# Attention 2: values from the rope projection's latents by an identity matmul, on eight cores

## The chip, the cores and the metric

The kernel runs on the 8 cores of one Trainium2 chip. Each core has 8 of the 64 sequences and a copy of the weights; the cores don't exchange data. The time is the device time of the slowest core in microseconds.

## The reference, cut to what matters

An image and a text sequence are joined (144 tokens of width 256), then come a first attention, a second attention with compressed keys and values, and a mixture of experts. The second attention is the part at hand. Keys and values share one latent of 32 numbers per token, and the values are a projection of that latent:

```python
ckv = x @ Wkva
kv_latent, k_rope = (ckv[:, :, :R], ckv[:, :, R:])      # R = 32
kv = (kv_latent @ Wkvb).reshape(b, t, H, NOPE).transpose(0, 2, 1, 3)
k = jnp.concatenate([kv, _rope(k_rope)], axis=-1)
v = jnp.concatenate([kv, jnp.zeros_like(k_rope)], axis=-1)
```

The kernel absorbs Wkvb into the query and output weights, so that its "values" are the latents themselves, 32 columns per token.

## The kernel before

Each engine has its own instruction stream, written out by hand, and semaphores order them. A "set" is one sequence of 144 tokens; each stage works through 8 sets. Features lie on the partitions and tokens along the free dimension. Attention 1 is a loop over s = 0..7, and its last two turns already hold the preparation of attention 2's sets 0 and 1. Attention 2 is a second loop over s, in which turn s computes the scores of set s and prepares set n = s + 1; the experts follow.

The names that matter, by engine, in the order in which a turn of attention 2's loop has them:

- TensorE: project_rope(n) (line 818) makes the rotary part of the queries in four groups, and in a fifth group, with the weights wkva (twice [latent, rope key] side by side), the latents and the rope key, with features on the partitions. weigh and weigh_rem finish set s-1. Then scores(0), project_nope(n) (line 800), scores 1 to 3, scores_rem, project_v(n) (line 827), project_out(s-1) (line 937), turn_max (line 870), the transposed scores (lines 879 to 885), the statistics of set s+2 (lines 787 and 793), and the weighing of the first pair (line 909).
- VectorE: turn(n) shuffles raw, nope_low(n) (line 980) writes the low part of the query, split_max (lines 1024, 1026), v_out(n) (line 1005) copies the values out of PSUM, residual (line 1045), rms_norm (line 972) writes xr for set s+2.
- ScalarE: two casts of the stack (line 1100), rope_raw(n) (lines 1081, 1082) copies the rope projection from PSUM to raw, the inverse sums, two casts more, nope_high(n) (lines 1073, 1076), the exponentials, and in turns 1 to 5 the splitting of expert weights (lines 1518, 1519).
- GpSimd: times_cos, divide, add_tiles, layer_norm (line 1150, the tile b_x), rope_low (line 1161), add_squares.
- SP issues the DMAs. stack(n) gathers the query of set n from four sources into one tile with 16 DMAs of 72 KB (line 756). The order is nope high, roped high, nope low, roped low. The first four wait for nope_high(n); the cast at line 1100 waits for all 16.

project_v writes into PSUM bank 4, in which project_nope's result lies until nope_low has read it; that is why it waits for nope_low. xr, which project_v reads, has one buffer, and so has raw. The values have two.

Of the kernel before, what the change touches and what calls it, by code (L numbers as in the profile page):

```python
# [14 lines left out]
P = 128  # L15
# [4 lines left out]
DT = D // P  # L20
HEADS, GROUPS, HPG = 16, 4, 4
# [22 lines left out]
def need(engine, semaphore, value):  # L44


    if isinstance(value, int) and value <= 0:
        return
    engine.wait_ge(semaphore, value)
# [613 lines left out]
def attention2(nc, ctx, sem, dram, ps, h, x2, shared, embed_sem, first_sem, raw_weights, seqs):  # L663
# [23 lines left out]
    raw = sb("b_raw", [P, RT, T])  # L687
# [5 lines left out]
    wkva = sb("b_wkva", [P, DT, P])  # L693
# [20 lines left out]
    xr = sb("b_xr", [P, DT, T])  # L714
# [107 lines left out]
    def project_v(pe, n):  # L822

        pe.wait_ge(sem["qnl"], n + 1)
        for i, first in enumerate((0, REM)):
            for k in range(DT):
                mm = pe.matmul(ps[:, 4, i * LAT:(i + 1) * LAT], xr[:, k, first:first + P], wkva[:, k, 0:LAT],  # L827
                               start=(k == 0), stop=(k == DT - 1))
        mm.then_inc(sem["v"], 1)

    def scores(pe, s, p, G):
# [133 lines left out]
    def rms_norm(dve, n):  # L965

        dve.wait_ge(sem["ir"], n + 1)
        dve.tensor_tensor(both[:], rstd[:], inv_rms[:], ALU.mult).then_inc(sem["both"], 1)
        dve.wait_ge(sem["both"], n + 1)
        need(dve, sem["v"], n)  # L970
        for t in range(DT):
            last = dve.scalar_tensor_tensor(out=xr[:, t, :], in0=xc[n % 2][:, t, :], scalar=w_ln[:, t:t + 1], in1=both[:],  # L972
                                            op0=ALU.mult, op1=ALU.mult)
        last.then_inc(sem["xr"], 1)
# [103 lines left out]
    def rope_raw(act, n):  # L1078

        act.wait_ge(sem["qr"], n + 1)  # L1080
        act.activation(raw[:, 0:3, :], ps[:, 4, 0:3 * T].rearrange("p (g j) -> p g j", g=3), ACT.Copy)
        act.activation(raw[:, 3:5, :], ps[:, 5, 0:2 * T].rearrange("p (g j) -> p g j", g=2), ACT.Copy).then_inc(sem["raw"], 1)  # L1082

# [91 lines left out]
    def prepare(dve):  # L1175
# [11 lines left out]
    stage.absorb_query, stage.absorb_value = absorb_query, absorb_value  # L1187
    stage.var, stage.project_nope, stage.project_rope, stage.project_v, stage.scores = (
        var, project_nope, project_rope, project_v, scores)
    stage.turn_max, stage.scores_t, stage.scores_t_rem, stage.weigh, stage.weigh_rem = (  # L1190
        turn_max, scores_t, scores_t_rem, weigh, weigh_rem)
    stage.project_out, stage.keep_query, stage.keep_value, stage.centre, stage.rms_terms, stage.rms_norm = (
        project_out, keep_query, keep_value, centre, rms_terms, rms_norm)
    stage.nope_low, stage.turn, stage.rotate, stage.v_out, stage.maxima = (
        nope_low, turn, rotate, v_out, maxima)
    stage.scores_rem, stage.maxima_rem, stage.cast_rem = scores_rem, maxima_rem, cast_rem
    stage.split_max, stage.weighed_out, stage.weighed_rem_out, stage.residual, stage.square = (
        split_max, weighed_out, weighed_rem_out, residual, square)
    stage.inv_std, stage.inv_mean_square, stage.nope_high, stage.rope_raw, stage.rope_short = (
        inv_std, inv_mean_square, nope_high, rope_raw, rope_short)  # L1200
    stage.rope_high, stage.cast, stage.max_rows, stage.exps, stage.exps_rem = (
        rope_high, cast, max_rows, exps, exps_rem)
# [1128 lines left out]
```

## Time and profile before

| | us |
|---|---|
| median of 3 runs | 453.53 |
| lowest, highest | 451.66, 454.42 |
| profiled execution | 454.89 |
| its span, slowest core (4) | 453.0 |
| fastest core's span (1) | 441.5 |
| TensorE busy, its weight loads | 396.9 (88%), 316.6 (70%) |
| VectorE, ScalarE, GpSimd busy | 247.1 (55%), 226.7 (50%), 158.6 (35%) |

The span runs from a core's first instruction to its last. The loop of attention 2 takes about 165 us of it, the experts the last 120. "PEld" in the rows is TensorE's weight load and "PE" the matmul behind it; a float32 matmul of the program has two records of each. SP's DMA issues are its queue's own rows, marked SPq. A number in brackets behind a row is the engine's idle time before it, with what released it.

### The profile page before, as it was taken

To read this page: it belongs to the slowest core of one execution; us is meant where nothing else is said; L and a number is where in the kernel's file an instruction comes from. 1 tells how busy PE (TensorE), PEld (TensorE's weight loads), DVE (VectorE), ACT (ScalarE), POOL (GpSimd) and SP (SyncE) were. 2 spreads that over 40 slices of the span, in tenths; PEclk is the share of its full clock that TensorE was granted. 3 is DMA by queue.
4 is the path that set the end of the run, shared out by engine and by line. 5 is a ranking of instruction groups with operands and counts; after the bars stand their busy time and mean duration, and the time that the engine had idled before them with its cause. 6 is when DMAs were issued, how large, how long until landed. Compare 5 with 4: busy or idle time off the path is not lost.

```text
span 453.0 us, 10014 instructions; the slowest of 8 cores (441.5 to 453.0 us)
## 1 busy us (share of the span) xinstructions
PE 396.9 (88%) x3808; PEld 316.6 (70%) x3808; DVE 247.1 (55%) x687; ACT 226.7 (50%) x513; POOL 158.6 (35%) x182
## 2 busy tenths in 40 slices
PE   4195599999989859899999999999799999999997
PEld 3083365666667525878778777878578888898886
DVE  5143557887777592737557474836363443544323
ACT  1033446755664524666667685766735453343221
POOL 3136324544333330515252432324342533343221
PEclk9677879999989865999999999999999999999999
DMA  7938761364344102033523334131200000000101
GB/s 166 236 121 195 141 119 51 85 119 84 73 82 102 32 22 58 21 89 105 141 73 111 80 98 99 56 93 41 67 1 1 2 0 1 35 1 0 37 0 36
DMA packets 26495, 32.56 MB, mean 72 GB/s; under 512 B 6268, under 2 KB 19740, under 8 KB 26448
## 3 DMA queue, kind: packets, MB, share of 16 engines
q1 hardware_dynamic: 25296, 31.07, 28.4%
q0 software_dynamic: 1152, 0.85, 1.3%
q8 instruction: 31, 0.51, 0.5%
q14 instruction: 16, 0.13, 0.1%
HBM read 18.54 MB, written 4.72 MB: 51 GB/s over the span
## 4 chain that ended last, share of the span: by engine, by line
PE 48%; DVE 18%; issue 11%; ACT 10%; DMA 6%; POOL 5%; SPq 2%; DVEq 0%; POOLq 0%; ACTq 0%
PE psum L1369 11%; PE psum L1394 6%; PE psum L937 3%; PE psum L386 3%; DMA a_spill<-a_part 3%; DVE a_nmax L446 3%; PE psum L388 3%; DMA h<-in_txt 2%; PE psum L401 2%; POOL b_roped_lo L1161 2%; PE psum L827 2%; ACT b_stack_b L1100 2%; PE psum L1379 2%; PE psum L372 2%; DVE m_up L1412 1%
## 5 line engine op out<-in xcount | busy, mean ns | idle before, releaser
L1369 PE MATMUL psum<-m_xn,m_up 128*128 128x384 f32 x324 | 61.6, 339 | 0.0
L1369 PEld LDWEIGHTS psum<-m_xn,m_up 128*128 128x128 f32 x324 | 56.2, 188 | 1.1 <-issue 0.8
L1564 POOL TENSOR_TENSOR m_hidden<-m_hidden,m_hidden 128x384 fp32r<-128x384 f32 x26 | 26.4, 1015 | 65.2 <-ACT m_hidden L1543 65.2
L1543 ACT ACTIVATE m_hidden<-m_hidden 128x384 fp32r<-128x384 f32 x26 | 13.7, 526 | 53.1 <-PE psum L1394 42.1
L1477 DVE TENSOR_TENSOR m_gated<-psum,m_silu 128x384 f32<-128x384 f32 x23 | 12.8, 558 | 44.3 <-PE psum L1369 28.6
L1155 POOL TENSOR_TENSOR b_with_cos<-b_raw,b_rope_cos 128x720 f32<-128x720 f32 x8 | 13.7, 1713 | 63.0 <-ACT b_raw L1082 63.0
L1394 PE MATMUL psum<-m_hidden,m_down 128*128 128x384 f32 x156 | 33.6, 352 | 0.0
L1394 PEld LDWEIGHTS psum<-m_hidden,m_down 128*128 128x128 f32 x156 | 26.0, 188 | 4.2 <-issue 4.0
L446 DVE TENSOR_REDUCE a_nmax<-psum 128x4 f32<-128x576 f32 x32 | 24.0, 752 | 6.5 <-PE psum L343 6.2
L545 ACT ACTIVATE a_prob<-psum 128x576 f32<-128x576 f32 x32 | 20.9, 652 | 11.3 <-PE psum L376 10.9
L1172 POOL TENSOR_TENSOR b_ot<-b_ouz,b_rz 128x576 f32<-128x576 f32 x8 | 14.8, 1844 | 24.4 <-ACT b_rz L1133 24.4
L309 PE MATMUL psum<-a_xn,a_wqk 128*128 128x144 f32 x128 | 21.8, 323 | 1.4 <-DVE a_xn L416 1.4
L1116 ACT ACTIVATE b_prob<-psum 128x512 f32<-128x512 f32 x32 | 18.9, 590 | 7.4 <-PE psum L885 7.4
L1010 DVE TENSOR_REDUCE b_nmax<-psum 128x4 f32<-128x512 f32 x32 | 21.1, 680 | 2.1 <-PE psum L845 2.1
L372 PE MATMUL psum<-a_stacks 128*128 128x144 bf16 x128 | 15.0, 246 | 7.3 <-DVE a_stacks L472 6.6
L339 PE MATMUL psum<-a_stacks 96*128 96x144 bf16 x128 | 15.1, 247 | 7.1 <-DMA a_stacks<-a_spill 3.7
L587 POOL TENSOR_TENSOR a_rest<-a_qk,a_part 128x288 f32<-128x288 f32 x16 | 11.7, 734 | 26.3 <-ACT a_part L525 26.2
L309 PEld LDWEIGHTS psum<-a_xn,a_wqk 128*128 128x128 f32 x128 | 19.3, 217 | 2.2 <-DVE a_xn L416 1.7
L818 PE MATMUL psum<-b_xr,b_wq_rope 128*128 128x144 f32 x128 | 18.5, 299 | 2.1 <-DVE b_xr L972 2.1
L386 PE MATMUL psum<-a_probrem,a_vrem 128*128 128x144 f32 x64 | 20.1, 403 | 0.1
L818 PEld LDWEIGHTS psum<-b_xr,b_wq_rope 128*128 128x128 f32 x128 | 16.9, 197 | 3.6 <-DVE b_xr L972 3.2
L1100 ACT ACTIVATE b_stack_b<-b_stacks 128x512 bf16<-128x512 f32 x32 | 18.2, 617 | 1.7 <-DMA b_stacks<-b_roped_lo 1.7
(247 smaller groups left out, 1027.4 us busy)
## 6 DMA issues: line engine op xcount, KB each, us to landing
a_stacks<-a_spill SPq DMA_DIRECT2D x64, 72.0 KB, 3.5
b_stacks<-b_nope SPq DMA_DIRECT2D x64, 72.0 KB, 2.1
a_spill<-a_part SPq DMA_DIRECT2D x24, 144.0 KB, 2.9
a_stacks<-a_spill SPq DMA_DIRECT2D x16, 144.0 KB, 3.5
b_stacks<-b_roped_hi SPq DMA_DIRECT2D x32, 72.0 KB, 2.1
b_stacks<-b_roped_lo SPq DMA_DIRECT2D x32, 72.0 KB, 2.1
m_raw_up<-in_up SPq DMA_DIRECT2D x4, 512.0 KB, 3.9
m_raw_down<-in_down SPq DMA_DIRECT2D x4, 256.0 KB, 4.0
```

Source lines behind the costliest of these rows:

```text
L309: mm = pe.matmul(ps[:, 4 + which, t * T:(t + 1) * T], wqk[:, k, 2 * which + t, :], xn[n % STAGES][:, k, :], start=(k == 0), stop=(k == DT ...
L372: pe.matmul(b[:, j // 2, (j % 2) * T:(j % 2 + 1) * T], stacked(s, 1, h, 0, P), stacked(s, 0, h, 0, T), start=True, stop=True)
L386: pe.matmul(b, v_place(p, g), prob_rem[g % 2][:], start=True, stop=False)
L446: dve.tensor_reduce(nmax[:, 0, HPG * g:HPG * g + HPG].rearrange("p (b j) -> p b j", b=2), two_heads(b).rearrange("p b (j k) -> p b j k", j ...
L545: act.activation(prob[g % 2][:].rearrange("p (b j) q -> p b (j q)", b=2), two_heads(b), ACT.Exp, scale=HD1 ** -0.5)
L818: mm = pe.matmul(ps[:, 4 + g // 3, (g % 3) * T:(g % 3 + 1) * T], w, xr[:, k, :], start=(k == 0), stop=(k == DT - 1))
L1010: dve.tensor_reduce(nmax[:, HPG * G:HPG * G + HPG], ps[:, G % 2, :].rearrange("p (m k) -> p m k", m=HPG), AX.X, ALU.max, negate=True).then ...
L1100: act.activation(stack_b[:, own, :], places(p)[:, own, 0:P].bitcast(F32), ACT.Copy).then_inc(sem["cast"], 1)
L1116: act.activation(prob_of(s, G)[:], ps[:, 4 + G % 2, :].rearrange("p (m q) -> p m q", m=HPG), ACT.Exp, scale=0.125).then_inc(sem["exp"], 1)
L1369: mm = pe.matmul(gu[b][w][:, 0:width], up_parts[a][:, i, k, w, :], xn_parts[p][x][:, k, :], start=(j == 0 and k == 0), stop=(j == 2 and k ...
L1394: mm = pe.matmul(y[t][:, 0:width], down_parts[a][:, i, t * P:(t + 1) * P], hidden_parts[b][x][:], start=(i == 0 and j == 0), stop=(i == AL ...
L1564: pool.tensor_tensor(hidden_parts[b][1][:], hidden[b][:], hidden_parts[b][0][:].bitcast(F32), ALU.subtract).then_inc(sem["lo"], 1)
```

## The change

project_v no longer multiplies xr by wkva. It takes the latents that project_rope has already made and rope_raw has copied to raw (group 4, rows 0 to 31 of the partitions), and turns tokens onto the partitions with one matmul for each of the two token ranges: the 128 tokens of raw are the stationary operand, 32 columns of a float32 identity the moving one. Three waits go with it. project_v waits for raw as well; rms_norm, which overwrites xr, waits for project_nope of the set before instead of project_v; rope_raw, which overwrites raw, waits for project_v of the set before.

```diff
     def project_v(pe, n):
 
         pe.wait_ge(sem["qnl"], n + 1)
+        pe.wait_ge(sem["raw"], n + 1)
         for i, first in enumerate((0, REM)):
-            for k in range(DT):
-                mm = pe.matmul(ps[:, 4, i * LAT:(i + 1) * LAT], xr[:, k, first:first + P], wkva[:, k, 0:LAT],
-                               start=(k == 0), stop=(k == DT - 1))
+            mm = pe.matmul(ps[:, 4, i * LAT:(i + 1) * LAT], raw[:, GROUPS, first:first + P], shared.ident_f[:, 0:LAT],
+                           start=True, stop=True)
         mm.then_inc(sem["v"], 1)
...
         dve.wait_ge(sem["both"], n + 1)
-        need(dve, sem["v"], n)
+        need(dve, sem["qn"], n)
         for t in range(DT):
...
     def rope_raw(act, n):
 
         act.wait_ge(sem["qr"], n + 1)
+        need(act, sem["v"], n)
         act.activation(raw[:, 0:3, :], ps[:, 4, 0:3 * T].rearrange("p (g j) -> p g j", g=3), ACT.Copy)
```

## Rows read from the trace of the kernel before

**Rows 1.** Cores view: span and mean granted TensorE clock of two cores.
```profile
core 4: 453.0 us, clock 0.931
...
core 6: 448.0 us, clock 0.947
```

**Rows 2.** The page's part 4: the chain that ended last, by line.
```profile
PE psum L1369 11%; PE psum L1394 6%; PE psum L937 3%; PE psum L386 3%; DMA a_spill<-a_part 3%; DVE a_nmax L446 3%; PE psum L388 3%; DMA h<-in_txt 2%; PE psum L401 2%; POOL b_roped_lo L1161 2%; PE psum L827 2%; ACT b_stack_b L1100 2%; PE psum L1379 2%; PE psum L372 2%; DVE m_up L1412 1%
```

**Rows 3.** Windows view, core 4: busy time by engine, clock, DMA share, GB/s.
```profile
160.00:181.00 21.00, 15.54 (x123) 9.00 (x120) 12.72 (x43) 8.22 (x20) 2.71 (x3) 0.55 0.18 43
...
250.97:271.59 20.62, 19.35 (x239) 16.08 (x239) 12.47 (x30) 14.21 (x31) 7.32 (x7) 1.00 0.36 98
```

**Rows 4.** Source view of line 827: count, min/median/max ns, first and last start; cores 4, 6.
```profile
L827 PE MATMUL psum<-b_wkva,b_xr x64: 242/276/297, 148.4 to 313.2; 128*128 128x32 f32 x64
...
L827 PE MATMUL psum<-b_wkva,b_xr x64: 242/276/297, 146.4 to 308.2; 128*128 128x32 f32 x64
```

**Rows 5.** Timeline, turn 2 of the loop: start us, duration us, engine, line, operation.
```profile
230.33 0.97 PEld L827 LDWEIGHTS psum<-b_wkva,b_xr 128*128 128x128 f32 x8 [0.30 <-DVE b_nope L980]
...
231.22 2.02 PEld L937 LDWEIGHTS psum<-b_ot,b_wo 128*128 128x128 f32 x16
...
232.09 0.18 DVE L1026 TENSOR_TENSOR b_nmax_parts<-b_nmax,b_nmax_parts 128x18 bf16<-128x18 f32 x1
...
233.17 0.10 PEld L870 LDWEIGHTS psum<-ident,b_nmax_parts 128*128 128x128 bf16 x1
...
234.11 0.79 POOL L1150 TENSOR_TENSOR b_x<-b_xc,b_rstd 128x288 f32<-128x288 f32 x1 [3.60 <-DVE x L1045]
```

**Rows 6.** Timeline of SP's issues: last four of sets 1 to 7, first four of set 3.
```profile
197.50 2.50 SPq L756 DMA_DIRECT2D b_stacks<-b_roped_lo  x4
...
218.28 2.49 SPq L756 DMA_DIRECT2D b_stacks<-b_roped_lo  x4
...
230.24 2.67 SPq L756 DMA_DIRECT2D b_stacks<-b_nope  x4
...
238.75 2.49 SPq L756 DMA_DIRECT2D b_stacks<-b_roped_lo  x4
...
259.52 2.49 SPq L756 DMA_DIRECT2D b_stacks<-b_roped_lo  x4
...
280.02 2.49 SPq L756 DMA_DIRECT2D b_stacks<-b_roped_lo  x4
...
299.63 3.26 SPq L756 DMA_DIRECT2D b_stacks<-b_roped_lo  x4
...
319.85 3.01 SPq L756 DMA_DIRECT2D b_stacks<-b_roped_lo  x4
```

**Rows 7.** Timeline of ScalarE: the first two casts of the stack, sets 1 to 7.
```profile
201.52 1.15 ACT L1100 ACTIVATE b_stack_b<-b_stacks 128x512 bf16<-128x512 f32 x2 [1.34 <-DMA b_stacks<-b_roped_lo]
...
222.27 1.15 ACT L1100 ACTIVATE b_stack_b<-b_stacks 128x512 bf16<-128x512 f32 x2
...
242.91 1.14 ACT L1100 ACTIVATE b_stack_b<-b_stacks 128x512 bf16<-128x512 f32 x2
...
263.53 1.15 ACT L1100 ACTIVATE b_stack_b<-b_stacks 128x512 bf16<-128x512 f32 x2
...
284.17 1.13 ACT L1100 ACTIVATE b_stack_b<-b_stacks 128x512 bf16<-128x512 f32 x2
...
304.38 1.15 ACT L1100 ACTIVATE b_stack_b<-b_stacks 128x512 bf16<-128x512 f32 x2 [0.34 <-DMA b_stacks<-b_roped_lo]
...
325.01 1.13 ACT L1100 ACTIVATE b_stack_b<-b_stacks 128x512 bf16<-128x512 f32 x2
```

**Rows 8.** Timeline in attention 1, behind the values of set 0.
```profile
149.52 0.22 DVE L1005 COPY b_v<-psum 128x64 f32<-128x64 f32 x1 [1.17 <-PE psum L827]
...
150.15 0.25 PEld L372 LDWEIGHTS psum<-a_stacks 128*128 128x128 bf16 x4 [0.78 <-DVE b_v L1005]
```

**Rows 9.** Tile view of b_nmax_parts: the cast at line 1024, min/median/max ns.
```profile
L1024 DVE CAST b_nmax_parts<-b_nmax x8: 178/180/1849, 192.1 to 330.6; 128x18 bf16<-128x18 f32 x8
```

## The prediction

> **What bounds the kernel now.** I read the cores view first. The slowest core, 4, spans 453.0 us, core 6 448.0 [rows 1]; all eight run the same program, so core 4 is the one to follow. The profiled execution took 454.89 us, 1.9 more than its span and 1.4 more than the median of the three runs, 453.53. What I find in the trace is a difference, and I subtract it from the median.
>
> The page's chain comes second. It gives 2% of the span to line 827, the values' projection [rows 2], about 9 us. That is an invitation to see the change as pure gain, so it has to be tested against what runs beside it. The windows by stretch come third: in attention 2 a turn of the loop takes 20.6 us at granted clock 1.00, the full level of 2.4 GHz, with TensorE busy for 19.35 of it; the end of attention 1 (160 to 181 us) has clock 0.55, near the 1.2 GHz level [rows 3].
>
> **What is removed.** project_v has 4 matmuls per set of tokens (two token ranges by two k), and the trace shows 64 records for 8 sets, so each float32 matmul is 2 load-and-matmul pairs [rows 4]. After the change there are 2 matmuls with the same shapes (128x128 stationary, 32 columns moving), so 4 pairs instead of 8. In the timeline the 8 loads begin at 230.33 and the next group's first load follows at 231.22 [rows 5]: 0.89 / 8 = 0.111 us a pair, 0.44 us less per set. Operands differ (rope latents against the identity), but the tile shapes and type are those of the rows, and no row makes the time of a load depend on its contents.
>
> **Does the next work use it?** Behind the values TensorE runs project_out (line 937), then turn_max (line 870), which needs the split maxima. VectorE ends these at 232.09 + 0.18 = 232.27, TensorE arrives at 233.17 [rows 5]: 0.90 us of slack, so the 0.44 isn't lost in that wait. Then line 937's result frees VectorE's residual, GpSimd's layer_norm (which stood idle 3.60 us for it, [rows 5]), and by way of the statistics and the exponentials ScalarE's cast of the next stack. Down to there everything moves 0.44 us forward.
>
> **What else ends at that cast.** The cast (line 1100) also needs 16 DMAs of the stack. SP issues them one behind the other with no gap: from 230.24 in set 3 to 238.75 + 2.49 = 241.24 [rows 6]. They start when nope_high is done, which lies ahead of project_v, and the only part made behind it, rope_low, follows layer_norm on GpSimd with 4.6 us to go (234.11 to 238.75, [rows 5, 6]). So this queue doesn't move. When does it land? In the two sets where ScalarE visibly waited for it, the issues end at 200.00 and 302.89 and the cast starts at 201.52 and 304.38 [rows 6, 7]: 1.5 us later (1.52 and 1.49; I use 1.49). Adding 1.49 to each group's end gives the landing, and the difference to the cast's start is the slack that the 0.44 can use:
>
> set 1: waits, 0. Set 2: 222.26 against 222.27, 0.01. Set 3: 242.73 against 242.91, 0.18. Set 4: 263.50 against 263.53, 0.03. Set 5: 284.00 against 284.17, 0.17. Set 6: waits, 0. Set 7: 324.35 against 325.01, 0.66, so the whole 0.44 counts [rows 6, 7].
>
> Sum over the seven sets of the loop: 0 + 0.01 + 0.18 + 0.03 + 0.17 + 0 + 0.44 = 0.83 us, not 7 x 0.44 = 3.1. The stall goes to the cast: it stands 0.44 us longer, or nearly, in sets 1 to 6. Behind the cast nothing gets shorter: rope_raw, the shuffle, the inverse sums and nope_high hang on the cast, and nope_high starts the next 16 issues. The loop is a ring of about 8 us from cast (222.27) to the first issue (230.24), 11.0 of issuing, 1.5 of landing [rows 6, 7].
>
> **Set 0** is projected inside attention 1. There VectorE idles 1.17 us for the values, and TensorE then waits 0.78 for the copy [rows 8]; no DMA queue of this size stands beside it. I count the full 0.44. Total 0.83 + 0.44 = 1.3 us.
>
> **The moved waits.** project_v also waits for raw, which project_nope ahead of it in TensorE's order has waited for already. rope_raw waits for the values of the set before, finished nearly a whole turn earlier; behind it in ScalarE's queue are the inverse sums and three casts, so a wait that did bite would cost at full price. rms_norm waits for project_nope instead of project_v of the set before; v_out ahead of it on VectorE has already waited for the latter, so nothing is gained. The trace shows no satisfied second wait by itself. From below it is 0; from above I take the longest lag between a release and a start in my rows, 149.74 (149.52 + 0.22) to 150.15, 0.41 us [rows 8], times seven for the ring, 2.9. I take 0, as these semaphores are up long before and the instruction ahead still runs. A gain from them is excluded, since no earlier release is waited for.
>
> **A rule weighed.** TensorE is busy for 19.35 us of the 20.62 and its weight loads for 16.08, ScalarE for 14.21 [rows 3]. The Trainium skill, Perfetto Trace Analysis, "Identifying the Most-Contended Engine", says to take the engine with the highest occupancy, for TensorE by its weight loads, and improve that one. By that rule the change pays its 3.5 us in full, by the slacks of this trace 1.3. The same page, "What DMA-bound means", names the issuing engine's sequencer as a bound of its own; here it is busy for only 11.0 of 20.6 us, and still each turn closes on it.
>
> **The rivals.**
>
> *All of it counts* (20%). For it: the page's chain runs through line 827 in every turn, and in 5 of 7 sets the cast shows no wait of its own. SP's sixteen issues take 11.0 us in set 3 where four groups at 2.49 would take 10.0, and sets 6 and 7 have last groups of 3.26 and 3.01 [rows 6]; without such slow issues the slack would be about 1 us a set, enough for all. Against it: slacks of 0.01 to 0.18 us. Time: 8 x 0.44 = 3.5, so 450.0. This is what the occupancy rule gives.
>
> *Nothing shows* (8%): attention 1 absorbs set 0's share as well, or second waits take 1 us. Time about 453.5.
>
> *The slow clock stretch moves* (6% to the fast side). Core 4 goes from its first to its last values in 164.8 us, core 6 in 161.8 [rows 4], 3.0 us apart. If TensorE's earlier arrival shortened the stretch on the slow cores: 453.5 - 1.3 - 3.0 = 449.2, or a little under.
>
> *VectorE meets GpSimd* (4%), the one that ends slower. The tiny cast at line 1024 takes 0.18 us in the middle and 1.85 at most [rows 9], with GpSimd running a long operation. In the loop the split maxima (232.09 to 232.27) lie 1.8 us ahead of layer_norm's start at 234.11 [rows 5]; the change brings that to 1.4. From the point where a GpSimd operation begins before 232.3 it costs 1.67 us a turn, 7 x 1.67 = 11.7, so 453.5 - 1.3 + 11.7 = 463.9. Since 1.4 us are left, unlikely. The Trainium skill, SBUF — State Buffer, "SBUF: two separate sides", calls the pair's shared port an exclusive lock held for the whole instruction; the 1.85 us row agrees.
>
> **How the numbers follow.** The likeliest case (62%) is that SP's queue absorbs most: 453.5 - 1.3 = 452.2 us. A measurement of this kernel can tell about 1% from no change, 4.5 us: faster is below 449.0, slower above 458.1. Even the full gain stays within. Faster takes the clock case and a tail, 7%; slower the collision, 4%; within 1% is 89%. The range goes from 449.8 (full gain) to 455.0 (the likeliest with 2.9 of wait costs, 455.1).
>
> **What would show it.** Line 827 falls to 32 pairs and about 0.44 us a set. The wait of ScalarE's cast for the stack's DMA grows from 2 visible cases to 6, by 0.3 to 0.44 us each. The period stays at 20.5 to 20.6 us, while turn_max comes 0.44 us earlier behind the values. A period near 20.2 us would mean that SP's queue isn't the ring, and the forecast is wrong; a period above 20.7 means that a new wait sits on ScalarE, at line 1081.

## The result and the profile after

The changed kernel takes 450.24 us (median of 10 runs, 449.17 to 451.62) against 452.50 for the kernel before beside it (451.31 to 455.1). The ratio is 0.9946, 95% interval 0.9922 to 0.997: 2.4 us faster, 1.4 to 3.5. The change is within 1%, as forecast, and the range of 449.8 to 455.0 held it, by 0.4 us. The forecast time was 452.2; of the 2.0 us between the two, 1.0 comes from the kernel before, whose median fell from 453.5 in three runs to 452.5 in ten. The forecast gain of 1.3 us is just under the interval, and the rival that all of it counts, 3.5 us, is at its upper end, so the whole times don't decide between them. The question of the experiments is therefore where the other 1.1 us come from, and where the rest of the 3.5 us that TensorE saves has gone.

The timeline of core 4 in turn 2, the rows that answer to [rows 5]:

```profile
226.71 0.52 PEld L827 LDWEIGHTS psum<-ident_f,b_raw 128*128 128x128 f32 x4 [0.29 <-DVE b_nope L980]
...
227.15 2.02 PEld L937 LDWEIGHTS psum<-b_ot,b_wo 128*128 128x128 f32 x16
...
228.47 0.18 DVE L1026 TENSOR_TENSOR b_nmax_parts<-b_nmax,b_nmax_parts 128x18 bf16<-128x18 f32 x1
...
229.10 0.10 PEld L870 LDWEIGHTS psum<-ident,b_nmax_parts 128*128 128x128 bf16 x1
...
230.04 0.79 POOL L1151 TENSOR_TENSOR b_x<-b_xc,b_rstd 128x288 f32<-128x288 f32 x1 [3.15 <-DVE x L1045]
```

Four pairs stand where eight were. From the values' start to turn_max it is 2.39 us, before 2.84, so the step itself gives its 0.44 us, and it reaches GpSimd, whose idle time before layer_norm falls from 3.60 to 3.15.

The waits of ScalarE on core 4, before and after, in the loop of attention 2 (total us, times, longest):

```profile
ACT b_stack_b L1100 <- DMA b_stacks<-b_roped_lo: 1.7, 2, 1.3
```

```profile
ACT b_stack_b L1101 <- DMA b_stacks<-b_roped_lo: 3.6, 4, 1.5
```

The forecast had every one of sets 1 to 6 wait visibly, and set 7 not. There are four visible waits on core 4, in sets 1, 3, 6 and 7, and two to four on the other cores. SP's last four issues and the casts of sets 2, 3 and 7:

```profile
214.66 2.49 SPq L756 DMA_DIRECT2D b_stacks<-b_roped_lo  x4
...
235.47 2.50 SPq L756 DMA_DIRECT2D b_stacks<-b_roped_lo  x4
...
316.08 3.77 SPq L756 DMA_DIRECT2D b_stacks<-b_roped_lo  x4
```

```profile
218.66 1.15 ACT L1101 ACTIVATE b_stack_b<-b_stacks 128x512 bf16<-128x512 f32 x2
...
239.47 1.15 ACT L1101 ACTIVATE b_stack_b<-b_stacks 128x512 bf16<-128x512 f32 x2 [0.54 <-DMA b_stacks<-b_roped_lo]
...
321.35 1.15 ACT L1101 ACTIVATE b_stack_b<-b_stacks 128x512 bf16<-128x512 f32 x2 [0.49 <-DMA b_stacks<-b_roped_lo]
```

Set 2 had 0.01 us of slack in the trace before and waits for nothing visible now; set 7 had 0.66 us [rows 6, 7] and now waits 0.49, because its last four issues took 3.77 us instead of 2.49. Landing is again 1.50 us behind the last issue (319.85 to 321.35, 237.97 to 239.47). It isn't always: three of the 27 casts that wait visibly on the eight cores, all in sets 6 and 7, start 2.67 to 2.76 us behind it, and what holds those transfers up isn't shown.

One core is too little to see an average, so the table takes all eight. A set's mark is the start of nope_high's second operation (line 1076), behind which SP's issues start. The columns are the time from mark 0 to mark 1, the turns from mark n to mark n+1, and from mark 7 to the end, each the mean over 8 cores of one profiled execution.

| kernel | 0 to 1 | 1 | 2 | 3 | 4 | 5 | 6 | turns 1 to 6 | 7 to end |
|---|---|---|---|---|---|---|---|---|---|
| before | 39.17 | 20.41 | 20.64 | 20.65 | 20.63 | 20.62 | 20.13 | 123.08 | 141.53 |
| after | 37.86 | 20.22 | 20.22 | 20.50 | 20.28 | 20.25 | 20.13 | 121.61 | 141.31 |

The six turns give 1.47 us, the segment behind set 0 gives 1.31, the end 0.22. Before, a turn of the middle was 20.60 to 20.75 us on every core. After, it is anything from 20.16 to 20.85: on some cores the full 20.61 - 0.44 = 20.17, on others more than before. Turn 3 on core 5 is one of the latter. Its two marks in the kernel before, in the one after, and in the changed kernel with fewer issues on SP (a_relief, below):

```profile
225.12 0.68 ACT L1076 ACTIVATE b_nope<-b_nope_b 128x576 fp32r<-128x576 bf16 x1
...
245.74 0.68 ACT L1076 ACTIVATE b_nope<-b_nope_b 128x576 fp32r<-128x576 bf16 x1
```

```profile
218.86 0.68 ACT L1076 ACTIVATE b_nope<-b_nope_b 128x576 fp32r<-128x576 bf16 x1
...
239.71 0.68 ACT L1076 ACTIVATE b_nope<-b_nope_b 128x576 fp32r<-128x576 bf16 x1
```

```profile
225.98 0.68 ACT L1090 ACTIVATE b_nope<-b_nope_b 128x576 fp32r<-128x576 bf16 x1
...
246.16 0.68 ACT L1090 ACTIVATE b_nope<-b_nope_b 128x576 fp32r<-128x576 bf16 x1
```

That is 20.62, 20.85 and 20.18 us.

The forecast had named two signs, and both came out otherwise: the waits, as said, and the period, which was to stay at 20.5 to 20.6 us. Turns 2 to 5 take 20.31 us in the mean. The prediction had said that a period near 20.2 would mean that SP's queue isn't the ring.

### The profile page after: what moved, and what is told of

It is laid out like the page before. It is cut to its first block, busy times and chain, and to the rows that moved or that the text cites. A ratio compares the mean times of both kernels' runs of the same rounds, so it can differ in the third digit from the quotient of the medians.

```text
span 449.3 us, 9965 instructions; the slowest of 8 cores (440.9 to 449.3 us)
## 1 busy us (share of the span) xinstructions
PE 392.5 (87%) x3776; PEld 313.0 (70%) x3776; DVE 247.0 (55%) x687; ACT 227.0 (51%) x513; POOL 158.6 (35%) x182
## 4 chain that ended last, share of the span: by engine, by line
PE 45%; DVE 19%; issue 11%; ACT 10%; DMA 5%; POOL 4%; SPq 4%; DVEq 0%; POOLq 0%; ACTq 0%
PE psum L1370 11%; PE psum L1395 6%; DVE a_nmax L446 3%; PE psum L386 3%; PE psum L937 3%; DMA a_spill<-a_part 2%; PE psum L388 2%; SPq L756 2%; ACT b_stack_b L1101 2%; PE psum L1380 2%; POOL b_roped_lo L1162 2%; PE psum L401 2%; DMA e_patches<-in_patches 2%; PE psum L372 2%; DVE a_nmax_parts L461 1%
## 5 line engine op out<-in xcount | busy, mean ns | idle before, releaser
L386 PE MATMUL psum<-a_probrem,a_vrem 128*128 128x144 f32 x64 | 19.2, 388 | 0.1
```

What stands on the lines that cost most here:

```text
L386: pe.matmul(b, v_place(p, g), prob_rem[g % 2][:], start=True, stop=False)
```

## The experiments

Two theories. The first, the ring: TensorE's path (20.6 us, 20.17 after) and a ring through SP's sixteen issues end nearly together at the stack's cast, and the later of the two sets each turn. The second: TensorE's path alone sets the turns, and what is missing from 3.5 us went to the added waits or was never there.

### Fewer issues on SP

In the kernel before (b_relief) and in the changed one (a_relief), ScalarE issues two of the sixteen DMAs of sets 1 to 7 behind rope_high, where it is idle (ACT_PARTS is (2, 3)):

```diff
+    def stack_high(act, n, q):
+        need_all(act, (sem["expr_in"], n - 1), (sem["st"], GROUPS * (n - 1)), (sem["rhi"], n + 1))
+        for j in ACT_PARTS:
+            stack_part(act, q, 1, j, roped_hi[q])
...
                         B.rope_high(act, n, 1 - p)
+                        B.stack_high(act, n, 1 - p)
```

stack_part is the DMA of line 756 for one j, and stack(n) on SP leaves those two out.

> The kernel before, with two of the sixteen stack DMAs of each set from 1 on (two of the four that carry roped high) issued by ScalarE behind rope_high, where it stands idle, instead of by SP. SP then issues 14, some 1.2 us less a set. Theory 1 (TensorE's path and SP's sixteen issues end nearly together at the stack's cast): the turns stay at 20.6 us, as TensorE's path sets them, and only the first turn's visible DMA wait (about 1.1 us on the cores) and the small ones of set 6 go: 1 to 1.5 us faster. Theory 2 (SP's queue is hidden; the change's gain is only TensorE's): no difference, 0 us. If ScalarE pays for the issues on the path, up to 7 x 1.2 = 8 us slower.

> The changed kernel with the same two DMAs a set on ScalarE. Theory 1: with SP's queue out of the way each turn falls to 20.62 - 0.44 = 20.17 us, where the changed kernel's mean turn is 20.27; with the first turn's wait gone as well it is 1.5 to 2 us faster than the changed kernel, so 4 to 4.5 us faster than before (ratio 0.990 to 0.991), and 3.1 to 3.5 us faster than the kernel before with the same relief. Theory 2: the same as the changed kernel, 2.3 us faster than before (0.995).

Measured against before: b_relief 1.0004 (0.9977 to 1.003), a_relief 0.9925 (0.9899 to 0.9951). The turns:

| kernel | 0 to 1 | 1 | 2 | 3 | 4 | 5 | 6 | turns 1 to 6 | 7 to end |
|---|---|---|---|---|---|---|---|---|---|
| b_relief | 38.33 | 20.33 | 20.61 | 20.62 | 20.62 | 20.61 | 20.08 | 122.88 | 142.00 |
| a_relief | 38.13 | 20.13 | 20.17 | 20.18 | 20.17 | 20.16 | 19.63 | 120.44 | 140.85 |

With SP relieved the changed kernel's turns 2 to 5 are 20.15 to 20.19 us on each of the eight cores, and its cast waits for no DMA except in set 1 of two cores (0.27 and 0.35 us). That is the ring theory's number, and the scatter of the changed kernel is gone: it came by way of SP's DMAs. The change is worth 2.44 us in six turns here, 1.47 without the relief. The whole time is 3.4 us under before (2.2 to 4.6), where I had expected 4 to 4.5; its interval overlaps that of the changed kernel, so it is the turns that tell the two apart.

b_relief was a miss for my expectation of 1 to 1.5 us. The wait of 1.1 us at set 1's cast goes, and rope_raw behind it, which needs project_rope, waits instead (core 0):

```profile
199.35 0.53 ACT L1095 ACTIVATE b_raw<-psum 128x432 f32<-128x432 f32 x1 [1.14 <-PE psum L832]
```

The visible DMA wait was not on the path; TensorE's release of the next operation was. ScalarE's two issues take 1.18 us, inside its idle time:

```profile
228.29 1.18 ACTq L764 DMA_DIRECT2D b_stacks<-b_roped_hi  x2
230.06 0.28 ACT L1124 ACTIVATE b_nt<-psum 128x128 bf16<-128x128 f32 x1 [1.88 <-PE psum L884]
```

### More issues on SP

Two of the sixteen DMAs are cut in halves, so SP issues 18 a set for the same bytes, and the waits for them count 18:

```diff
             for j in range(HPG):
...
+                halves = 2 if slot == 1 and j >= 2 else 1
+                g = GROUPS // halves
+                for i in range(halves):
+                    first = (j * GROUPS + i * g) * T
+                    sp.dma_start(stacks[q][Q * slot:Q * slot + Q, first:first + g * T].bitcast(F32),
+                                 src[Q * j:Q * j + Q, i * g:i * g + g, :].rearrange("p g j -> p (g j)").bitcast(F32)).then_inc(sem["stack"], 16)
```

> The kernel before with two of the stack's sixteen DMAs cut in halves, so that SP issues 18 a set; the bytes are the same. Theory 1 (ring through SP's queue): two issues more are about 1.2 us; the ring is then 8.0 + 12.2 + 1.5 = 21.7 us against TensorE's 20.6, so each of the six turns goes from 20.6 to 21.6 or 21.7, and the kernel is 6 to 7 us slower (ratio about 1.014). Theory 2 (SP's queue well hidden): within 1 us.

> The changed kernel with the same 18 issues a set. Theory 1: the same turns of 21.6 to 21.7 us as the kernel before with 18 issues, as the queue sets both; the change then brings only set 0's 0.4 us and what the last set gives, together under 1 us. Theory 2: the change brings its 3.1 to 3.5 us here too.

Measured: b_load 1.0183 (1.0149 to 1.0218), a_load 1.0144 (1.011 to 1.0178). The six turns take 129.13 and 128.69 us, single turns 20.8 to 22.1 and, in b_load, 23.3 and 23.7 on two cores, whose casts start 2.7 and 3.4 us behind SP's last issue. The kernel before is 8.3 us slower with them (6.7 to 9.9), just over the 6 to 7 expected. So the same change brings 0.44 us over six turns with 18 issues, 1.47 with 16, 2.44 with 14; TensorE saves 6 x 0.44 = 2.64 in each. The cores scatter by 4 us with 18 issues, so 0.44 can't be told from 0. With 16, the cores of one execution give 1.47 within about 0.5, and a_old0 below, which has the identity matmul in sets 1 to 7 as well, takes 122.15 us for the six turns, a gain of 0.93. With 18, every cast of either kernel waits visibly for the DMAs, 56 of 56; with 16 it is 10 before and 27 after, with 14 none and two. That is the dose and response of a queue that runs beside the path. b_load's cast shows it (core 6):

```profile
ACT b_stack_b L1104 <- DMA b_stacks<-b_roped_lo: 9.5, 6, 4.1
```

Between the two ratios lie 1.8 us, where I had expected under 1. The rest of them lies outside the turns: 38.65 against 37.16 from mark 0 to 1, 142.96 against 142.25 at the end.

### The waits alone

```diff
     def project_v(pe, n):
 
         pe.wait_ge(sem["qnl"], n + 1)
+        pe.wait_ge(sem["raw"], n + 1)
...
     def rope_raw(act, n):
 
         act.wait_ge(sem["qr"], n + 1)
+        need(act, sem["v"], n)
```

> The kernel before with only two of the change's waits added: project_v also waits for raw, rope_raw also waits for the values of the set before. Theory 1: both semaphores are up long before; 0 us, within 0.3 us. Rival: a second wait costs TensorE or ScalarE 0.1 to 0.4 us a set, so 1 to 3 us slower, and the change's own gain would be that much larger without them.

Measured 0.9997 (0.997 to 1.0024). Most middle turns are 20.61 to 20.64 us, as before, with a few longer ones up to 21.16; the six turns take 123.28 us in the mean, before 123.08. A cost of 0.1 to 0.4 us in each set isn't there: it would show in every turn. The third moved wait, rms_norm's, has no run of its own; that it costs nothing is argued, and the 20.17 us turns of a_relief, which has all three, are just 0.44 below 20.61.

### Twice the pairs

```diff
-        for i, first in enumerate((0, REM)):
+        for i, first in list(enumerate((0, REM))) * 2:
```

> The kernel before with the values' projection done twice over (16 load-and-matmul pairs a set instead of 8, same result). At 0.111 us a pair that is 0.89 us more a set. Theory 1: what is added costs in full except where the cast waits for a DMA already (about 0.9 us in set 1, 0.3 in set 6): 8 x 0.89 - 1.2 = 5.9 us slower (ratio 1.013), against 2.3 us gained for half as many pairs removed: additions cost in full, removals are capped. Theory 2 (TensorE's path alone, gain and loss alike): twice the gain, 4.6 us slower (1.010). If the pairs were hidden: 0.

Measured 1.019 (1.0144 to 1.0235), 8.6 us, 6.5 to 10.7, where I had expected 5.9. Turns 2 to 5 are 21.50 to 21.53 us on all cores, 0.89 more than 20.62, so 8 pairs cost 8 x 0.111, each pair in full. Turns 1 and 6 pay nearly as much, 21.19 against 20.41 and 20.97 against 20.13: my deduction of 1.2 us for the DMA waits of sets 1 and 6 was wrong, in set 1 for the reason that b_relief showed. Adding costs nearly in full, removing brings what SP's queue allows.

### Set 0 with its old projection

In the changed kernel, only the projection of set 0 is put back, with rms_norm's wait for it in set 1:

```diff
+        if n == 0:
+            for i, first in enumerate((0, REM)):
+                for k in range(DT):
+                    mm = pe.matmul(ps[:, 4, i * LAT:(i + 1) * LAT], xr[:, k, first:first + P], wkva[:, k, 0:LAT],
+                                   start=(k == 0), stop=(k == DT - 1))
+            mm.then_inc(sem["v"], 1)
+            return
```

> The changed kernel, but set 0 (projected inside attention 1) keeps its old projection with 8 pairs; sets 1 to 7 have the identity matmul. Theory 1 (set 0's arrival 0.44 us earlier also lets a third of the cores leave the stretch at half clock behind it about 1.6 us sooner): the segment from set 0's to set 1's nope_high returns to the 38.0 to 38.6 us of all kernels with the old projection (40.7 on cores with the long stretch), no core shows 36.2 to 36.7, and the kernel is 0.4 to 1.1 us slower than the changed one, 1.3 to 2 us faster than before (0.996 to 0.997). Rival (the 36 us segments are chance): some cores show 36.2 to 36.7 here as well, and the mode alone moves by 0.44.

Measured 0.9967 (0.994 to 0.9995), as expected; the interval overlaps that of the changed kernel, so the segment has to decide. From mark 0 to 1 it is 38.16 to 38.58 us on all eight cores. Over all profiled executions with the old projection of set 0 (six kernels, 48 cores, the doubled one left out) the segment is 38.0 to 38.6 us, or 40.7 on five of the cores, never lower, mean 38.58. With the identity matmul for set 0 (five kernels, 40 cores) it is about 37.9, four times 40.3, and on 15 cores 36.2 to 36.7, mean 37.53. So set 0 is worth 1.05 us in the mean, not 0.44. The usual value moves by 0.47 (38.34 to 37.86), about the 0.44 of the pairs; the rest is the 15 cores.

Most of the 15 differ in their clock. Over the whole segment, twelve of them (36.2 to 36.3 us) have a mean granted clock of 0.86. The usual cores with the identity matmul have 0.82, one of them 0.78, and the four long ones 0.70. None of the 48 cores with the old projection is above 0.82. The other three of the 15, at 36.66 and 36.67 us, have 0.81 or 0.82 like the usual ones, so for them the mean clock isn't the reason. In steps of five from 145 us, the granted clock of one core of each kind is:

| core (segment) | 145 | 150 | 155 | 160 | 165 | 170 | 175 |
|---|---|---|---|---|---|---|---|
| after, 0 (37.85) | 0.74 | 0.92 | 1.00 | 0.61 | 0.50 | 0.87 | 1.00 |
| a_relief, 0 (36.21) | 1.00 | 1.00 | 0.88 | 0.50 | 0.59 | 1.00 | 1.00 |
| after, 1 (36.67) | 0.87 | 0.79 | 0.89 | 0.50 | 0.58 | 1.00 | 1.00 |
| after, 4 (40.25) | 0.86 | 0.80 | 0.89 | 0.50 | 0.50 | 0.50 | 0.57 |

The long segment goes with two more steps at half clock (0.50, 1.2 GHz). The core at 36.21 us keeps the full clock up to 155 us, where the others lose some, and is back at it by 170. That set 0's matmuls decide whether a core can have a short segment is shown by 15 of 40 against 0 of 48; which operation makes the difference, and what sets the three cores at 36.67 apart, isn't.

### The identity matmuls moved into a gap

Sets 1 to 7 go between scores 1 and scores 2, into free columns of bank 6, and no longer wait for nope_low. VectorE's v_out moves with them, from behind the split maxima to ahead of nope_low. Without and with the relief (moved, moved_relief):

```diff
                     B.scores(pe, s, p, 1)
+                    if n < seqs:
+                        B.project_v(pe, n)
                     B.scores(pe, s, p, 2)
                     B.scores(pe, s, p, 3)
                     B.scores_rem(pe, s, p)
-                    if n < seqs:
-                        B.project_v(pe, n)
...
+                        B.v_out(dve, n, 1 - p)
                         B.nope_low(dve, n)
```

> The changed kernel with the identity matmuls of sets 1 to 7 moved ahead, between scores 1 and scores 2, where TensorE stands idle for some 0.5 us, into free columns of bank 6, so that they no longer wait for nope_low; VectorE copies them out ahead of nope_low, where it idles too. TensorE's path behind scores_rem loses another 0.44 us and the 0.3 us wait for nope_low, capped by the split maxima, which leave 0.46 us: a turn of 19.7 us on its own. Theory 1: SP's queue sets the turns at 20.0 to 20.5 us, so it is hardly faster than the changed kernel, 0 to 1 us. Theory 2: 7 x 0.46 = 3.2 us faster than the changed kernel, 5.6 us faster than before.

> The same move together with two of the sixteen DMAs a set on ScalarE. Theory 1: with 14 issues the ring is about 19.2 us plus slow issues, so TensorE's path sets the turn at 19.7 us, 0.46 us under the 20.17 of the changed kernel with the relief: 3.2 us faster than that one, 6.5 to 7 us faster than before (ratio 0.985). Rival: the maxima of the scores or ScalarE set the turn and it stays at 20.17 us: then no faster than the changed kernel with relief, 0.9925.

Measured: moved 0.9951 (0.9922 to 0.998), moved_relief 0.9824 (0.9785 to 0.9863). The move alone leaves the six turns at 121.43 us (the changed kernel 121.61); with two issues fewer on SP they are 117.13, the middle ones 19.40. It is the fastest version of the study: 8.0 us under the kernel before, 6.2 to 9.7. Both times are within what the first theory expected, but the turn is shorter than its 19.7 us. In sets 3 to 5 ScalarE's cast waits for the DMAs on no core; set 1, set 6 and one core's set 2 still have such waits, up to 0.86 us. In the timeline of moved_relief the matmuls stand in the gap (core 1), and a turn later turn_max waits for the split maxima:

```profile
221.08 0.53 PEld L847 LDWEIGHTS psum<-ident_f,b_raw 128*128 128x128 f32 x4
...
221.59 0.10 PEld L862 LDWEIGHTS psum<-b_masks,ident 128*128 128x128 bf16 x1
...
245.26 0.10 PEld L890 LDWEIGHTS psum<-ident,b_nmax_parts 128*128 128x128 bf16 x1 [0.30 <-DVE b_nmax_parts L1046]
```

The turn is 0.77 us shorter than 20.17, where I had allowed 0.46. I had taken the split maxima at turn_max as the cap. They aren't: turn_max now waits 0.30 us for them and the turn is shorter all the same. The path that I take instead goes by project_out, which stands ahead of turn_max and whose result frees the residual and GpSimd. It would gain the 0.44 of the pairs and the 0.3 of the wait for nope_low, 0.74 together. v_out no longer stands ahead of the residual on VectorE either (0.22 us), and no run separates the two.

### The old projection in the same gap

```diff
-            mm = pe.matmul(v_place(n)[:, i * LAT:(i + 1) * LAT], raw[:, GROUPS, first:first + P], shared.ident_f[:, 0:LAT],
-                           start=True, stop=True)
+            for k in range(DT):
+                mm = pe.matmul(v_place(n)[:, i * LAT:(i + 1) * LAT], xr[:, k, first:first + P], wkva[:, k, 0:LAT],
+                               start=(k == 0), stop=(k == DT - 1))
```

> As the kernel with the moved identity matmuls and the relief, but with the old projection (8 pairs from xr and wkva) at the moved place for all sets. Theory 1 (the place decides, not the number of pairs): the gap between scores 1 and scores 2 takes about 0.5 us of the 0.89, and what sticks out delays scores 2 by up to 0.4 us, on a path that has slack at the cast of the remainder: turns of 19.4 to 19.8 us, so 0.980 to 0.988 against before. Rival (the number of pairs decides wherever they stand): turns 0.44 us longer than with the identity, 19.85, so 3.5 us slower than that kernel, 0.990.

Measured 0.9889 (0.9854 to 0.9924), just slower than I expected, and the rival's 0.990 is inside the interval, so the turns have to decide. The six take 118.00 us, 0.87 more than with the identity, that is 0.15 a turn and not 0.44: 20.04 and 19.80 in turns 2 and 3, then 19.44 and 19.50. Turn 2 does cost the rival's 0.4 us (20.04 against 19.65 in the mean, 19.60 on most cores), and why it alone does isn't shown. In turn 3, five cores wait for SP's DMAs (19.81 to 20.19 us), the other three take 19.49 or 19.50. One of the five, core 4:

```profile
236.06 1.15 ACT L1122 ACTIVATE b_stack_b<-b_stacks 128x512 bf16<-128x512 f32 x2 [0.57 <-DMA b_stacks<-b_roped_lo]
```

So the place brings most in the turns (122.88 with the old projection at its old place, 118.00 here), and the cheaper matmuls little once they are hidden. From mark 0 to 1 it is 38.60 against 37.45, as set 0 can't be moved in this way and keeps its 8 pairs.

## Why the prediction was right, and where it was off

- *What is removed.* Right: 0.111 us a pair, 0.44 a set, shown by the 20.17 us turns of a_relief and, the other way, by the 21.51 of the doubled one.
- *The next work uses it.* Right in effect. The slack named, 0.90 us at turn_max, was not the one that counts, as the moved kernel showed; project_out is the likelier link.
- *The second path at the cast.* That SP's issues take a part of the gain was right, and it is the main step: six turns gave 1.47 us of 2.64, and two issues more or fewer on SP move that to 0.44 or 2.44. The page's chain through line 827 alone would have promised all of it. That they absorb most of it was wrong. The forecast left 0.39 us of the 2.64 in these turns; 1.47 came through, 0.93 in a_old0. The period and the number of waits, named as signs, missed for the same reason, and the reading given to the second, that a period near 20.2 us means that SP's queue isn't the ring, doesn't hold: with a slack that differs from core to core, the mean lies between 20.17 and 20.62 us, and the ring sets some turns and not others.
- *The slack of each set.* This is the term that was mis-sized. I summed 0.39 us for sets 2 to 6 from one core of one execution; over the cores it was 0.42 + 0.15 + 0.35 + 0.37 + 0 = 1.29. In most sets one group of four issues is long, by an amount that differs each time (2.67 to 3.68 us for 2.49 on core 4 before), so the slack of a single trace is a draw and not a property of the set. The trace before had seven more cores to draw from: by the same reckoning, with at most 0.44 a set, they give 0.21, 0.13, 0.27, 0.29 and 0.01 in the mean, 0.91 us. That is more than half of the way from 0.39 to 1.29, and beside a_old0's 0.79 for the same sets the rest may be scatter.
- *Set 1.* Counted at 0, since its cast waited for a DMA; it gave 0.19. That wait stands ahead of rope_raw, for which TensorE's release comes about as late, as b_relief showed.
- *Set 7.* Counted at 0.44 for its 0.66 us of slack; the end segment gave 0.22, and 0.45 with SP relieved (140.85 against the 141.3 that most cores show before). Core 4 was one of four cores whose cast came 1.5 us behind SP's last issue there, with nothing to spare.
- *Set 0.* 0.44 forecast, 1.05 found, by way of the clock. The rival on the slow clock stretch had the place and the sign, with a chance of 6%; 15 of 40 cores show it, and it was priced at 3.0 us for the slow cores, where it is 2 us on cores that weren't slow. The 0.44 of the main case is there too, as the usual cores moved from 38.3 to 37.9.
- *The moved waits.* Right at nothing, for the two that were run alone.
- *The collision of VectorE and GpSimd.* It didn't come: in the kernel after, the cast at line 1024 takes 0.18 us in the first seven sets of every core and 1.85 in the last set only, which was the one long case before.

The sum then reads: 1.47 for sets 1 to 6, 0.22 for set 7 and 1.05 for set 0, 2.7 us in the mean over the cores, against 2.4 (1.4 to 3.5) measured on the slowest core. The two largest misses, 0.9 us at the slack of sets 2 to 6 and 0.6 at set 0, have the same sign; the range held the result because it reached down to the full gain, which was another case's number.

## What to carry to other kernels

Before an item on the chain of work is priced, look for what else ends at the next meeting point, also in the queue that issues DMAs: here sixteen issues, 11 us of a 20.6 us turn, took about half of the gain in the turns without ever being busy all the time. The slack there is to be taken as a mean over all cores, since one core's trace holds one draw of the slow issues, and even the mean of eight has some scatter. And a wait that the trace shows at one operation may cost nothing, if the operation behind it is released later still; taking issues off the queue paid only together with the shorter TensorE path.

## What the runs showed of the hardware that was not expected

- SP's issues of 72 KB take 0.59 to 0.62 us each, but in most sets one group of four is longer, up to 3.77 us for 2.49 on core 4 of the kernel after. With 14 issues on SP such groups are still there (a_relief, core 4: four in 3.19 us, then 2.49 in the next set):

```profile
234.67 3.19 SPq L764 DMA_DIRECT2D b_stacks<-b_roped_lo  x4
...
255.62 2.49 SPq L764 DMA_DIRECT2D b_stacks<-b_roped_lo  x4
```

  What makes it slow wasn't tried.
- The same issues on ScalarE's queue mostly cost it the same, 1.18 us for two (up to 2.70 now and then), and stood in an idle stretch of 1.88 us, where the turns didn't pay for them.
- From SP's last issue to the cast that waits for it is 1.5 us as a rule, and 2.67 to 2.76 us in three of 27 cases of the kernel after, all in sets 6 and 7.
- Work removed ahead of a stretch at half clock can change how much of the clock is granted around it: 0.44 us less at set 0 made the segment about 2 us shorter on 15 of 40 cores (38.3 to 36.3), and on 12 of them the mean granted clock of the segment is 0.86, which none of the 48 cores with the old projection shows (0.71 to 0.82).
